# Three layer norms: rows split into two bf16 pieces and turned by the DMA engines instead of TensorE

## The chip, the cores and the metric

The kernel runs on one core of a Trainium2 chip. Times are microseconds on the device. The metric is the time of one execution, median over runs. A core has TensorE (PE, matrix products, writes PSUM), VectorE (DVE), ScalarE (ACT), GpSimd (POOL), SyncE (SP, whose queue issues most DMAs) and 16 DMA engines.

## The reference, cut to what matters

```python
def _layernorm(x, axis=-1, eps=1e-05):
    m = jnp.mean(x, axis=axis, keepdims=True)
    v = jnp.var(x, axis=axis, keepdims=True)
    return (x - m) / jnp.sqrt(v + eps)
...
    x = x + _L0_attn_ref(_layernorm(x, axis=-1), ...)    # state space block
    x = x + _L0_xattn_ref(_layernorm(x, axis=-1), ctx_512, ctx_512, ...)
    x = x + _L0_ffn_ref(_layernorm(x, axis=-1), ...)     # mixture of experts
    x = x + _L1_attn_ref(_layernorm(x, axis=-1), ...)    # grouped-query attention
    x = x + _L1_xattn_ref(_layernorm(x, axis=-1), ctx_512, ...)   # latent attention
    x = x + _L1_ffn_ref(_layernorm(x, axis=-1), ...)     # gated feed-forward, 1408 wide
```

x has 16 x 128 tokens (2048) of 512 float32 values. Before each of the six layers every token's row is normalised to mean 0 and variance 1. The fourth, fifth and sixth norm (n3, n4 and n5 in the kernel's names, which count from 0) are those that the change touches.

## The kernel before, in words

x stays in SBUF as the tile X: 16 token tiles of 128 tokens (on the partitions) by 512 values. The stages run one after the other, with a barrier of all engines between them. The products of the last three stages contract over the 512 values, so their operand has to have the values on the partitions: each norm writes its result transposed, as zh and zl, two bf16 tiles of 128 x 4 x 2048, high piece and low piece (z minus the high piece); products are made of three bf16 matmuls (lines 1062 to 1064).

stage_norm (line 1067) does this. ln_stats_dve and ln_stats_act (lines 141 to 172) take the statistics of all 16 tiles: 16 bn_stats operations on VectorE, some small ones, and a root on ScalarE. Then a loop goes over the 16 tiles, two buffers deep. For a tile, VectorE normalises (norm, line 1123, writes z in float32, called n_z in the trace), TensorE transposes its four 128 x 128 blocks into a PSUM bank (line 1156), ScalarE copies the bank to the high piece (high, line 1146), VectorE subtracts the high piece from the bank into the low piece (low, line 1128). VectorE's order is norm of tile i, then low of tile i - 1. norm of tile i waits for the transposes of tile i - 2, the transposes of tile i for low of tile i - 2, which frees the bank. `staggered` writes such orders out: each part has a lag in tiles, some turns are peeled and the rest becomes a loop with registers.

What a norm's block does beside this differs:
- n3 (stage_gqa): first_loads on SyncE brings two tables and the first weights (3.5 MB); prepare on GpSimd makes a mask and tables and then splits the weights into bf16 pieces in 8 pieces of 896 columns (split_piece, lines 1755 and 1757), two operations each, GpSimd's last work of the block.
- n4 (stage_latent): first_loads loads the first head's weights, a table, wk, and 16 blocks wo (256 KB each, four buffers, line 2187), each waiting for the combination three before it (c_ps). `beside` adds three parts to the loop: combine on TensorE (wk by wo of one head into a bank of its own, line 2194), comb_high on ScalarE (line 2200), comb_low on VectorE (line 2206). GpSimd has nothing to do.
- n5 (stage_ffn): first_loads brings scales and two weight chunks; first_splits on GpSimd splits both (lines 2491 to 2496).

Of the kernel before, what the change touches and what calls it, by code (L numbers as in the profile page):

```python
# [10 lines left out]
ALU = mybir.AluOpType  # L11
ACT = mybir.ActivationFunctionType
AX = mybir.AxisListType
F32 = mybir.dt.float32
BF16 = mybir.dt.bfloat16
# [4 lines left out]
P = 128  # L20
NT = 16
D = 512
KD = D // P
LN_EPS = 1e-5
# [18 lines left out]
class Steps:  # L43
# [11 lines left out]
    def wait(self):  # L55
        self.eng.wait_ge(self.sem, self.base + self.n)
# [40 lines left out]
def at(ap, i):  # L97

    if isinstance(i, int):
        return ap[:, i, :]  # L100
    return ap[:, bass.ds(i, 1), :].rearrange("p a b -> p (a b)")


def col(ap, i):

    return ap[:, i:i + 1] if isinstance(i, int) else ap[:, bass.ds(i, 1)]
# [62 lines left out]
def ln_stats_act(act, var, var_ready, std_ready, n_ready):  # L169

    act.wait_ge(var_ready, n_ready)
    act.activation(var[:, 3, :], var[:, 2, :], ACT.Sqrt).then_inc(std_ready, 1)
# [996 lines left out]
            staggered(pe, NT, [(0, transpose)] + ([(1, logits)] if gate else []) + beside_t(pe), peel=NT if beside else 2)  # L1169


def stage_route(c, d, lg, zeros_out):


# [3 lines left out]
    nc = c.nc  # L1178
# [7 lines left out]
    with ExitStack() as tmp, nc.Block() as block:  # L1186
# [23 lines left out]
        s, a_ready, eq_ready, eq_low = sem("steps"), sem("aff_ready"), sem("eq_ready"), sem("eq_lower_ready")  # L1210
# [509 lines left out]
def stage_gqa(c, d):  # L1720
# [4 lines left out]
    nc = c.nc  # L1725
# [11 lines left out]
    with ExitStack() as keep:  # L1737
        zh = c.sb("g1_zh", [P, KD, NT * P], BF16, ctx=keep)
        zl = c.sb("g1_zl", [P, KD, NT * P], BF16, ctx=keep)
        tmp = keep  # L1740
# [20 lines left out]
        with ExitStack() as early:  # L1761
            tab = c.sb("g1_tab", [P, 2, DH1], ctx=early)
            ln = c.sb("g1_ln", [P, 4, DH1], ctx=early)
            bs = c.sb("g1_bias_sin", [P, H5, DH1], ctx=early)
            t_in, tsteps, m0, m_ok = sem("tables_loaded"), sem("table_steps"), sem("mask_zeroed"), sem("mask_ready")

            def first_loads(sp):
                sp.dma_start(tab[:], d["rope"]).then_inc(t_in, 16)
                sp.dma_start(ln[:], d["qk_ln"]).then_inc(t_in, 16)
                load_set(sp, 0)  # L1770

            def prepare(g):
                g.memset(mask[:], 0.0).then_inc(m0, 1)
                g.wait_ge(m0, 1)

                g.affine_select(out=mask[:], in_=mask[:], compare_op=ALU.is_ge, fill=-1e30, base=0,
                                pattern=[[0, HS], [-1, P]], channel_multiplier=1).then_inc(m_ok, 1)

                step = Steps(g, tsteps)
                g.wait_ge(t_in, 32)  # L1780
                cos, sin = tab[:, 0, :], tab[:, 1, :]
                for h0, n, w, b in ((0, HS, ln[:, 0, :], ln[:, 1, :]), (HS, 1, ln[:, 2, :], ln[:, 3, :])):
                    hh = slice(h0, h0 + n)
                    step(g.tensor_tensor(WC[:, hh, :], repeated(w, n), repeated(cos, n), ALU.mult))
                    step(g.tensor_tensor(RB[:, hh, :], repeated(b, n), repeated(cos, n), ALU.mult))
                    for a in range(2):
                        step(g.tensor_tensor(WS[:, hh, a::2], repeated(w[:, 1 - a::2], n), repeated(sin[:, a::2], n), ALU.mult))
                        step(g.tensor_tensor(bs[:, hh, a::2], repeated(b[:, 1 - a::2], n), repeated(sin[:, a::2], n), ALU.mult))
                step.wait()
                step(g.tensor_tensor(flat(RB[:]), flat(RB[:]), flat(bs[:]), ALU.add))  # L1790
                g.wait_ge(w_in, 32)
                for j in range(PIECES):
                    split_piece(g, 0, j, 0, lambda ap: ap[:, j * NPC:(j + 1) * NPC])

            stage_norm(c, "n3", zh, zl, early_sync=first_loads, early_gpsimd=prepare)
        raw = c.sb("g1_raw", [P, 2, H5 * DH1], ctx=tmp)
        rc = c.sb("g1_rc", [P, H5 * DH1], ctx=tmp)
        rsn = c.sb("g1_rs", [P, H5 * DH1], ctx=tmp)
# [347 lines left out]
def stage_latent(c, d):  # L2146
# [3 lines left out]
    nc = c.nc  # L2150
# [8 lines left out]
    with ExitStack() as keep:  # L2159
# [16 lines left out]
        with ExitStack() as early:  # L2176
            wk, wo = c.sb("l1_wk", [P, NH2, DC2], ctx=early), c.sb("l1_wo", [P, 4, D], ctx=early)
            wk_in, wo_in = sem("wk_loaded"), [sem(f"wo_loaded_{s}") for s in range(4)]
            c_ps, ch_ready, cl_ready = (sem(x) for x in ("comb_psum", "ch_ready", "cl_ready"))

            def first_loads(sp):
                load_head(sp, 0)
                sp.dma_start(tab[:], d["rope_q"]).then_inc(t_in, 16)
                sp.dma_start(wk[:], d["w_kckv"].rearrange("h k d -> k h d")).then_inc(wk_in, 16)
                for h in range(NH2):
                    wait(sp, c_ps, h - 3)
                    sp.dma_start(wo[:, h % 4, :], d["w_lo"][h * P:(h + 1) * P]).then_inc(wo_in[h % 4], 16)

            def combine(pe):
                def f(h, s):  # L2190
                    pe.wait_ge(wk_in, 16)
                    pe.wait_ge(wo_in[h % 4], (h // 4 + 1) * 16)
                    wait(pe, cl_ready, h - 1)
                    pe.matmul(bank(c, 4 + h % 2), wk[:, h, :], wo[:, h % 4, :], start=True, stop=True).then_inc(c_ps, 1)
                return (1, f)

            def comb_high(act):
                def f(h, s):
                    act.wait_ge(c_ps, h + 1)
                    act.activation(at(ch, h), bank(c, 4 + s), ACT.Copy).then_inc(ch_ready, 1)  # L2200
                return (1, f)

            def comb_low(dve):
                def f(h, s):
                    dve.wait_ge(ch_ready, h + 1)
                    dve.tensor_tensor(at(cl, h), bank(c, 4 + s), at(ch, h), ALU.subtract).then_inc(cl_ready, 1)
                return (2, f)

            stage_norm(c, "n4", zh, zl, early_sync=first_loads, beside=(comb_low, comb_high, combine))
        wh, wl = sb("wh", [P, 3, W_HEAD], BF16), sb("wl", [P, 3, W_HEAD], BF16)  # L2210
        hkh, hkl = sb("hkh", [P, 2, 512], BF16), sb("hkl", [P, 2, 512], BF16)
        kr = sb("kr", [DR2, 4, 512])
# [255 lines left out]
def stage_ffn(c, d):  # L2468
# [3 lines left out]
    nc = c.nc  # L2472

    def sem(s):
        return c.sem("ff_" + s)

    with ExitStack() as keep:
# [29 lines left out]
            for e in range(2):  # L2507
                split(g, e, e)

        stage_norm(c, "n5", zh, zl, early_sync=first_loads, early_gpsimd=first_splits)  # L2510
        sl, hf = c.sb("ff_silu", [P, 2, 512], ctx=keep), c.sb("ff_h", [P, 2, 512], ctx=keep)
        hh, hl = c.sb("ff_hh", [P, 2, 512], BF16, ctx=keep), c.sb("ff_hl", [P, 2, 512], BF16, ctx=keep)
        g_ps, u_ps, sl_ready, hf_ready, hh_ready, hl_ready, y_done = (
# [4 lines left out]
        with nc.Block() as block:  # L2518
            @block.sync
            def _(sp):  # L2520
                def load(i, s):
                    sp.wait_ge(wl_ready, i + 1)
                    load_chunk(sp, i + 2, s)

                staggered(sp, FC - 2, [(0, load)])
                for g in range(NB):
                    sp.wait_ge(y_done, (U - NB + g + 1) * 4)
                    sp.dma_start(d["out"][g * 4:(g + 1) * 4].rearrange("b t d -> t b d"), c.X[:, g * 4:(g + 1) * 4, :]).then_inc(stored, 16)
                sp.wait_ge(stored, NB * 16)
# [149 lines left out]
```

## Time and profile before

| | us |
|---|---|
| median of 3 runs (3870.98 to 3871.88) | 3871.68 |
| the profiled execution's own time | 3870.51 |
| its span, first to last instruction | 3868.8 |
| n3: statistics from 1623, loop from 1636.13, next stage from | 1669.27 |
| n4: statistics from 2552, loop from 2565.80, next stage from | 2597.86 |
| n5: statistics from 3466, loop from 3488.05, next stage from | 3515.07 |

Times within the span count from its start. A row of a timeline gives the start, the duration, the engine, the line, the operation, the tile written and those read, the number of such in a row, and in brackets how long the engine was idle before and what ended that. Busy time of TensorE is that of pipelined matmuls. PEclk is the granted clock as a share of 2.4 GHz.

### The profile page before, as it was taken

To read this page: it belongs to the slowest core of one execution; us is meant where nothing else is said; L and a number is where in the kernel's file an instruction comes from. 1 tells how busy PE (TensorE), PEld (TensorE's weight loads), DVE (VectorE), ACT (ScalarE), POOL (GpSimd) and SP (SyncE) were. 2 spreads that over 40 slices of the span, in tenths; PEclk is the share of its full clock that TensorE was granted. 3 is DMA by queue.
4 is the path that set the end of the run, shared out by engine and by line. 5 is a ranking of instruction groups with operands and counts; after the bars stand their busy time and mean duration, and the time that the engine had idled before them with its cause. 6 is when DMAs were issued, how large, how long until landed. Compare 5 with 4: busy or idle time off the path is not lost. (4 is left out here: it accounts for less than half of the span.)

```text
span 3868.8 us, 61974 instructions
## 1 busy us (share of the span) xinstructions
PE 3244.1 (84%) x17538; PEld 2011.6 (52%) x17538; DVE 2858.2 (74%) x4632; ACT 1533.1 (40%) x2546; POOL 1769.6 (46%) x1168
## 2 busy tenths in 40 slices
PE   3389973899898446789898989959999999978999
PEld 1168841688575423356565656625555555544444
DVE  5789967899776563579888888866777777775555
ACT  3577735677343121133232323334444444432111
POOL 1289932899311045244344342206665666641221
PEclk9689986899899568889999999979999999998999
DMA  3100011000201163210101000020000000000001
GB/s 123 44 1 0 0 44 44 1 0 0 60 19 39 75 211 80 91 39 1 38 0 38 0 0 0 0 87 17 17 8 16 16 16 16 8 19 25 24 24 43
DMA packets 56662, 124.52 MB, mean 32 GB/s; under 512 B 9580, under 2 KB 19292, under 8 KB 53888
## 3 DMA queue, kind: packets, MB, share of 16 engines
q1 hardware_dynamic: 50368, 113.64, 8.3%
q0 software_dynamic: 3920, 8.44, 1.1%
q10 hardware_dynamic: 2288, 1.34, 0.1%
q8 instruction: 48, 0.79, 0.1%
q14 instruction: 38, 0.31, 0.0%
HBM read 102.76 MB, written 20.64 MB: 32 GB/s over the span
## 5 line engine op out<-in xcount | busy, mean ns | idle before, releaser
L709 DVE TENSOR_TENSOR_SCAN X<-wq_in,pair 128x1024 f32<-128x1024 f32 x256 | 562.4, 2264 | 49.5 <-ACT wq_in L674 24.5
L751 POOL TENSOR_TENSOR X<-X,cbc 128x1024 f32<-128x1024 f32 x256 | 539.8, 2137 | 22.8 <-DVE X L709 19.9
L803 PE MATMUL pair<-X,ident_f 128*128 128x256 f32 x2048 | 486.8, 381 | 14.4 <-POOL X L751 14.4
L803 PEld LDWEIGHTS pair<-X,ident_f 128*128 128x128 f32 x2048 | 371.5, 191 | 64.6 <-POOL X L751 19.9
L674 ACT ACTIVATE wq_in<-dt,A 128x508 f32 (+1 forms) x512 | 325.3, 707 | 131.7 <-DVE X L709 131.5
L2331 POOL TENSOR_TENSOR l_yl<-l_A,l_yh 128x512 bf16<-128x512 f32 x192 | 222.1, 1157 | 275.4 <-ACT l_yh L2298 275.4
L1858 POOL TENSOR_TENSOR g_rstd<-g_var,minus_half 128x5 f32<-128x5 f32 x64 | 102.2, 1597 | 518.6 <-DVE g_var L1963 518.6
L1062 PE MATMUL pair<-g_wh,g_zh 128*128 (+2 forms) x768 | 267.3, 348 | 24.8 <-POOL g_wl L1757 23.0
L2360 DVE SCALAR_TENSOR_TENSOR X<-pair,l_rsum,X 128x512 f32 (+1 forms) x256 | 190.4, 746 | 106.4 <-PE pair L1064 106.4
L1063 PE MATMUL pair<-g_wl,g_zh 128*128 (+2 forms) x768 | 267.1, 348 | 0.0
L1064 PE MATMUL pair<-g_wh,g_zl 128*128 (+2 forms) x768 | 267.1, 348 | 0.0
L2325 POOL TENSOR_TENSOR l_A<-l_A,l_B 128x512 f32<-128x512 f32 x192 | 241.1, 1270 | 53.2 <-DVE l_B L2351 53.1
L792 PE MATMUL pair<-b_diag,dtuT 128*128 128x256 bf16 x1024 | 156.9, 277 | 13.8 <-DVE X L709 11.4
L1156 PE MATMUL pair<-ident_f,n_z 128*128 128x128 f32 x256 | 63.4, 402 | 101.3 <-DVE n_z L1123 101.2
L1062 PE MATMUL pair<-ff_zh,ff_wh 128*128 (+1 forms) x352 | 134.5, 382 | 1.8 <-PEq L1079 1.8
L2351 DVE TENSOR_TENSOR l_A<-pair,l_tab 128x512 f32<-128x512 f32 x192 | 131.5, 685 | 5.6 <-POOL l_yl L2331 1.6
L1063 PE MATMUL pair<-ff_zl,ff_wh 128*128 (+1 forms) x352 | 134.5, 382 | 0.0
L1064 PE MATMUL pair<-ff_zh,ff_wl 128*128 (+1 forms) x352 | 134.4, 382 | 0.0
L2494 POOL TENSOR_TENSOR ff_wh<-ff_wf,zero 128x1536 bf16<-128x1536 f32 x11 | 30.2, 2748 | 227.4 <-PE pair L1064 227.3
L2351 DVE TENSOR_TENSOR l_B<-pair,l_tab 128x512 f32<-128x512 f32 x192 | 130.9, 682 | 3.3 <-PE pair L1064 3.3
L792 PEld LDWEIGHTS pair<-b_diag,dtuT 128*128 128x128 bf16 x1024 | 99.6, 99 | 57.8 <-DVE X L709 15.5
L1853 POOL TENSOR_TENSOR g_rs<-g_raw,g_wsin 128x320 f32<-128x320 f32 x128 | 126.3, 1005 | 0.0
(415 smaller groups left out, 8343.3 us busy)
## 6 DMA issues: line engine op xcount, KB each, us to landing
l_wf<-in_w_latent SPq DMA_DIRECT2D x16, 768.0 KB, 4.2
g_wf<-in_w_qkv SPq DMA_DIRECT2D x4, 2560.0 KB, 8.9
ff_wf<-in_ff_w SPq DMA_DIRECT2D x11, 768.0 KB, 4.3
cbc<-c_rows SPq DMA_DIRECT2D x8, 1024.0 KB, 7.4
ex_wf<-in_ex_w SPq DMA_DIRECT2D x8, 1024.0 KB, 5.9
ex_kept<-kept_counts SPq DMA_DIRECT2D x7, 1024.0 KB, 8.0
expert_sums<-moe_zeros SPq DMA_DIRECT2D x1, 4864.0 KB, 14.7
w_in_f<-in_w_in SPq DMA_DIRECT2D x1, 4096.0 KB, 13.4
```

The lines of the kernel that those rows point to most:

```text
L674: ins = act.activation(out[:, :, n, 1:], src[:, :, 1:], ACT.Exp, scale=col(at(c.A, i), nq * SN + n))
L709: dve.tensor_tensor_scan(hst[:, k % RING, :], a, PR[k % 2][:], 0.0, ALU.mult, ALU.add).then_inc(h_ready, 1)
L751: g.tensor_tensor(hst[:, k % RING, :], hst[:, k % RING, :], cbc[:, nq, b0 * SN * P:(b0 + 2) * SN * P], ALU.mult).then_inc(hc_ready, 1)
L792: ins = pe.matmul(out[:, :, hh * HP:(hh + 1) * HP], dtuT[:, s, (b0 + b) * 2 + hh, :], bdiag[:, b0 + b, hh, nq * SN:(nq + 1) * SN, :], star ...
L803: ins = pe.matmul(out, c.ident_f[:], src[:, :, n, :], start=False, stop=(nq == NST // SN - 1 and p == 1 and n == SN - 1))
L1062: pe.matmul(out, lh, rh, start=start, stop=False)
L1063: pe.matmul(out, lh, rl, start=False, stop=False)
L1064: return pe.matmul(out, ll, rh, start=False, stop=stop)
L2325: g.tensor_tensor(A[:, n, :], A[:, n, :], B[:, n, :], ALU.add).then_inc(y_ready, 1)
L2331: g.tensor_tensor(yl[:, s * NQC + n, :], A[:, n, :], yh[:, s * NQC + n, :], ALU.subtract).then_inc(yl_ready, 1)
L2351: ins = dve.tensor_tensor(rows(buf[:, chunk, :]), src, repeated(tab[:, which, chunk, :], 4), ALU.mult)
L2360: dve.scalar_tensor_tensor(xt, b_out[j % 2], at(rsum, i % 4)[:, j:j + 1], xt, ALU.mult, ALU.add).then_inc(x_done, 1)
```

## The change

A new function stage_norm_rows takes the place of stage_norm for n3, n4 and n5. VectorE normalises a tile as before. ScalarE copies z from SBUF to a bf16 high piece and VectorE subtracts it from z into a bf16 low piece, both still with tokens on the partitions, in zp, four tiles deep. SyncE waits for the low piece and issues two transposing copies of 128 x 512, one for each piece, that write zh and zl; their semaphores (one for each of the four buffers) let ScalarE overwrite the buffer, and SyncE waits for all of them at the end. TensorE and PSUM have no part in it. All loops are written out in full (peel=NT). norm of tile i waits for low of tile i - 2. In n4 the 16 loads of wo move from SyncE's queue to GpSimd's, since SyncE's is now taken by the copies.

```diff
--- before.py
+++ after.py
@@ -1167,6 +1167,75 @@
             staggered(pe, NT, [(0, transpose)] + ([(1, logits)] if gate else []) + beside_t(pe), peel=NT if beside else 2)
+def stage_norm_rows(c, name, zh, zl, early_sync=None, early_gpsimd=None, beside=None):
+    nc = c.nc
+    def sem(s):
+        return c.sem(f"{name}_{s}")
+    with ExitStack() as tmp, nc.Block() as block:
+        z = c.sb(f"{name}_z", [P, 2, D], ctx=tmp)
+        zp = c.sb(f"{name}_pieces", [P, 4, 2, D], BF16, ctx=tmp)
+        var_ready, std_ready, steps = sem("var_ready"), sem("std_ready"), sem("ln_steps")
+        z_ready, hi_ready, lo_ready = sem("z_ready"), sem("zh_ready"), sem("zl_ready")
+        turned = [sem(f"transposed_{s}") for s in range(4)]
+        beside_v, beside_s, beside_t = ((lambda eng, f=f: [f(eng)]) if f else (lambda eng: []) for f in beside or (None,) * 3)
+        @block.sync
+        def _(sp):
+            if early_sync:
+                early_sync(sp)
+            for i in range(NT):
+                sp.wait_ge(lo_ready, i + 1)
+                for w, ap in enumerate((zh, zl)):
+                    sp.dma_start_transpose(ap[:, :, i * P:(i + 1) * P], zp[:, i % 4, w, :]).then_inc(turned[i % 4], 16)
+            for s in range(4):
+                sp.wait_ge(turned[s], NT // 4 * 32)
+        if early_gpsimd:
+            @block.gpsimd
+            def _(g):
+                early_gpsimd(g)
+        @block.vector
+        def _(dve):
+            step = Steps(dve, steps)
+            ln_stats_dve(dve, step, lambda t: at(c.X, t), c.st[:], c.var[:], std_ready, var_ready,
+                         c.mean[:], c.rstd[:], NT, 1, LN_EPS)
+            def norm(i, s):
+                wait(dve, lo_ready, i - 1)
+                dve.tensor_scalar(z[:, s, :], at(c.X, i), col(c.mean, i), col(c.rstd, i),
+                                  ALU.subtract, ALU.mult).then_inc(z_ready, 1)
+            def low(i, s):
+                dve.wait_ge(hi_ready, i + 1)
+                dve.tensor_tensor(zp[:, i % 4, 1, :], z[:, s, :], zp[:, i % 4, 0, :], ALU.subtract).then_inc(lo_ready, 1)
+            staggered(dve, NT, [(0, norm), (1, low)] + beside_v(dve), peel=NT)
+        @block.scalar
+        def _(act):
+            ln_stats_act(act, c.var[:], var_ready, std_ready, 1)
+            def high(i, s):
+                act.wait_ge(z_ready, i + 1)
+                wait(act, turned[i % 4], i // 4 * 32)
+                act.activation(zp[:, i % 4, 0, :], z[:, s, :], ACT.Copy).then_inc(hi_ready, 1)
+            staggered(act, NT, [(0, high)] + beside_s(act), peel=NT)
+        if beside:
+            @block.tensor
+            def _(pe):
+                staggered(pe, NT, beside_t(pe), peel=NT)
 def stage_route(c, d, lg, zeros_out):
@@ -1792,7 +1861,7 @@
                 for j in range(PIECES):
                     split_piece(g, 0, j, 0, lambda ap: ap[:, j * NPC:(j + 1) * NPC])
-            stage_norm(c, "n3", zh, zl, early_sync=first_loads, early_gpsimd=prepare)
+            stage_norm_rows(c, "n3", zh, zl, early_sync=first_loads, early_gpsimd=prepare)
         raw = c.sb("g1_raw", [P, 2, H5 * DH1], ctx=tmp)
         rc = c.sb("g1_rc", [P, H5 * DH1], ctx=tmp)
         rsn = c.sb("g1_rs", [P, H5 * DH1], ctx=tmp)
@@ -2182,9 +2251,11 @@
                 load_head(sp, 0)
                 sp.dma_start(tab[:], d["rope_q"]).then_inc(t_in, 16)
                 sp.dma_start(wk[:], d["w_kckv"].rearrange("h k d -> k h d")).then_inc(wk_in, 16)
+            def output_loads(g):
                 for h in range(NH2):
-                    wait(sp, c_ps, h - 3)
-                    sp.dma_start(wo[:, h % 4, :], d["w_lo"][h * P:(h + 1) * P]).then_inc(wo_in[h % 4], 16)
+                    wait(g, c_ps, h - 3)
+                    g.dma_start(wo[:, h % 4, :], d["w_lo"][h * P:(h + 1) * P]).then_inc(wo_in[h % 4], 16)
             def combine(pe):
                 def f(h, s):
@@ -2206,7 +2277,7 @@
                     dve.tensor_tensor(at(cl, h), bank(c, 4 + s), at(ch, h), ALU.subtract).then_inc(cl_ready, 1)
                 return (2, f)
-            stage_norm(c, "n4", zh, zl, early_sync=first_loads, beside=(comb_low, comb_high, combine))
+            stage_norm_rows(c, "n4", zh, zl, early_sync=first_loads, early_gpsimd=output_loads, beside=(comb_low, comb_high, combine))
         wh, wl = sb("wh", [P, 3, W_HEAD], BF16), sb("wl", [P, 3, W_HEAD], BF16)
         hkh, hkl = sb("hkh", [P, 2, 512], BF16), sb("hkl", [P, 2, 512], BF16)
         kr = sb("kr", [DR2, 4, 512])
@@ -2507,7 +2578,7 @@
             for e in range(2):
                 split(g, e, e)
-        stage_norm(c, "n5", zh, zl, early_sync=first_loads, early_gpsimd=first_splits)
+        stage_norm_rows(c, "n5", zh, zl, early_sync=first_loads, early_gpsimd=first_splits)
         sl, hf = c.sb("ff_silu", [P, 2, 512], ctx=keep), c.sb("ff_h", [P, 2, 512], ctx=keep)
         hh, hl = c.sb("ff_hh", [P, 2, 512], BF16, ctx=keep), c.sb("ff_hl", [P, 2, 512], BF16, ctx=keep)
         g_ps, u_ps, sl_ready, hf_ready, hh_ready, hl_ready, y_done = (
```

## Rows read from the trace of the kernel before

**Rows 1.** The page: busy times of the whole span.

```profile
PE 3244.1 (84%) x17538; PEld 2011.6 (52%) x17538; DVE 2858.2 (74%) x4632; ACT 1533.1 (40%) x2546; POOL 1769.6 (46%) x1168
```

**Rows 2.** Windows: the loops of the fourth, fifth and sixth norm.

```profile
core 0: us, PE busy (x) PEld busy (x) DVE busy (x) ACT busy (x) POOL busy (x), PEclk, DMA share, GB/s
1636.13:1669.27 33.14, 17.83 (x64) 11.46 (x64) 29.74 (x32) 9.55 (x16) 29.34 (x16) 0.50 0.00 0
2565.80:2597.86 32.06, 26.31 (x96) 12.74 (x96) 28.03 (x48) 19.11 (x33) 0.00 (x0) 0.92 0.33 99
3488.05:3515.07 27.02, 16.65 (x64) 11.58 (x64) 17.85 (x32) 9.55 (x16) 0.00 (x0) 0.50 0.00 0
```

**Rows 3.** Timeline, fourth norm (start us, us, what): a tile, the end.

```profile
1650.68 1.86 POOL L1755 TENSOR_TENSOR g_wh<-g_wf,zero 128x896 bf16<-128x896 f32 x1
...
1651.06 1.12 PE L1156 MATMUL pair<-ident_f,n_z 128*128 128x128 f32 x4 [0.83 <-DVE n_z L1123]
1651.10 0.69 DVE L1128 TENSOR_TENSOR g_zl<-pair,g_zh 128x512 f32 x1
1651.70 1.12 DVE L1123 TENSOR_SCALAR n_z<-X,ln_mean,ln_rstd 128x512 f32 x1
...
1664.15 1.95 POOL L1757 TENSOR_TENSOR g_wl<-g_wf,g_wh 128x896 bf16<-128x896 f32 x1
...
1668.30 0.69 DVE L1128 TENSOR_TENSOR g_zl<-pair,g_zh 128x512 bf16<-128x512 f32 x1 [1.14 <-ACT g_zh L1146]
...
1669.31 0.59 PE L1062 MATMUL pair<-g_wh,g_zh 128*128 128x512 bf16 x1 [1.77 <-PEq L1079]
```

**Rows 4.** Groups by line, GpSimd, 1634 to 1669 us.

```profile
L1757 POOL TENSOR_TENSOR g_wl<-g_wf,g_wh 128x896 bf16<-128x896 f32 x8 | 15.6, 1946 | 0.6
L1755 POOL TENSOR_TENSOR g_wh<-g_wf,zero 128x896 bf16<-128x896 f32 x8 | 14.7, 1835 | 0.0
```

**Rows 5.** Groups by line, VectorE, loops of the fourth and sixth norm.

```profile
L1123 DVE TENSOR_SCALAR n_z<-X,ln_mean,ln_rstd 128x512 f32 (+1 forms) x16 | 19.9, 1252 | 0.0
...
L1128 DVE TENSOR_TENSOR ff_zl<-pair,ff_zh 128x512 f32 (+1 forms) x16 | 11.0, 689 | 8.9 <-ACT ff_zh L1146 8.9
L1123 DVE TENSOR_SCALAR n_z<-X,ln_mean,ln_rstd 128x512 f32 (+1 forms) x16 | 8.5, 539 | 0.0
```

**Rows 6.** Timeline, statistics of the sixth norm beside GpSimd's split.

```profile
3477.07 3.09 POOL L2496 TENSOR_TENSOR ff_wl<-ff_wf,ff_wh 128x1536 bf16<-128x1536 f32 x1
3477.51 2.69 DVE L155 TENSOR_TENSOR ln_var<-ln_stats 128x16 f32<-128x16 f32 x1
...
3481.51 2.78 POOL L2494 TENSOR_TENSOR ff_wh<-ff_wf,zero 128x1536 bf16<-128x1536 f32 x1
3481.59 2.73 DVE L160 TENSOR_TENSOR ln_var<-ln_var 128x16 f32<-128x16 f32 x1
```

**Rows 7.** Timeline, ends of the sixth and of the fifth norm.

```profile
3514.11 0.69 DVE L1128 TENSOR_TENSOR ff_zl<-pair,ff_zh 128x512 bf16<-128x512 f32 x1 [0.16 <-ACT ff_zh L1146]
...
2568.16 1.92 PE L2194 MATMUL pair<-l_wo,l_wk 128*128 128x512 f32 x2
...
2596.24 0.60 ACT L2200 ACTIVATE l_ch<-pair 128x512 bf16<-128x512 f32 x1 [0.42 <-PE pair L2194]
```

**Rows 8.** One tile's operations: ff_hh in the last stage (ns min/median/max).

```profile
L2547 ACT ACTIVATE ff_hh<-ff_h x44: 629/629/630, 3523.7 to 3854.4; 128x512 bf16<-128x512 f32 x44
L2564 DVE TENSOR_TENSOR ff_hl<-ff_h,ff_hh x44: 691/693/2749, 3524.4 to 3855.1; 128x512 bf16<-128x512 f32 x44
```

**Rows 9.** DMA issues: KB each, median us to landing.

```profile
token_rows<-n_z SPq DMA_DIRECT2D x16, 256.0 KB, 2.1
...
kept_counts<-kept_count SPq DMA_DIRECT2D x1, 56.0 KB, 1.6
```

**Rows 10.** Operations of token_rows: SyncE's time to issue one DMA.

```profile
L1102 SPq DMA_DIRECT2D token_rows<-n_z x16: 332/333/1212, 1261.6 to 1298.3; - x16
```

**Rows 11.** DMA queue, 1021 to 1230 us: packets, MB, share.

```profile
q1 hardware_dynamic: 10203, 6.12, 10.5%
```

## The prediction, made before the changed kernel was run

> **What bounds the kernel now.** I read the page first, for the weight of each engine [rows 1]: TensorE is busy for 84% of the span, but the change touches none of the long stages, only three norms in front of them, so the share says little and each norm has to be read alone. The windows of the three loops over 16 tiles [rows 2] sum to 92.2 us, 2.4% of the span; that is all that can be won. Each stage ends at a barrier, so in each norm the question is which engine comes last.
>
> *Fourth norm.* The timeline shows two things side by side [rows 3]. The transposes run four to a tile in 1.12 us. GpSimd splits the next stage's weights all along, in 16 operations of 1.89 us on average (15.6 + 14.7 us over 16) [rows 4], the last one ending at 1664.15 + 1.95 = 1666.1. VectorE's last subtraction ends at 1669.0. So GpSimd alone allows a gain of 2.9 us here and no more. The normalising operation on VectorE takes 1252 ns beside GpSimd and 539 ns without it [rows 5]. At 1651.70 it starts, GpSimd's operation ends at 1652.54, and it ends at 1652.82 [rows 3]: it waits for GpSimd to finish and then needs 0.28 us. The subtraction that reads PSUM keeps its 0.69 us all the while.
>
> *Fifth norm.* GpSimd is idle, VectorE is busy for 28.0 of 32.1 us with three operations a tile [rows 2]: VectorE is the bound, at 1.8 us a tile. Its loop ends with the last comb_low, behind the ScalarE copy of 2596.24, at 2597.6 [rows 7].
>
> *Sixth norm.* VectorE is busy for 17.9 of 27.0 us [rows 2], 8.9 us of its idle time wait for ScalarE [rows 5]; the loop goes round VectorE, TensorE and ScalarE with two PSUM banks. It starts at 3488.05 and ends at 3514.8 [rows 7]: 26.8 us.
>
> **The change, part by part.**
> 1. *Removed: 192 transposes in float32, and PSUM.* They leave the chain. In the sixth norm a tile then costs VectorE one normalisation (0.54) and one subtraction (0.69); two following operations overlap by about 0.08 each as the starts in the loop show (1651.10 to 1651.70 for a 0.69 us operation) [rows 3], so about 1.1 us a tile. ScalarE's copy from SBUF is 0.63 us [rows 8] and fits beside it. The fifth norm keeps comb_low: 1.1 + 0.6 = about 1.7 us a tile.
> 2. *The subtraction moves from PSUM to SBUF.* By itself this costs nothing: 0.693 us for the same operation on SBUF operands against 0.689 [rows 5, 8]. Its worst case is 2.749 us [rows 8], and the statistics of the sixth norm show what this is: tiny two-operand SBUF operations of VectorE take 2.69 and 2.73 us, each ending with the GpSimd operation beside it [rows 6]. The Trainium skill states this as a rule (SBUF — State Buffer, Who interferes with whom): a VectorE instruction with two SBUF inputs and a GpSimd instruction that reads SBUF exclude each other, and the second to issue waits for the first to end; the trace agrees, with those 2.69 and 2.73 us. In the fourth norm VectorE then has two blocked operations a tile where it had one. Each GpSimd operation lets one pass, so a tile costs two of them: 2 x (1.89 - 0.28) + 0.28 + 0.69 = 4.2 us. GpSimd's 16 take 16 x 1.61 + 8 x 0.28 + 8 x 0.69 = 33.5 us and end at 1635.5 + 33.5 = 1669.0, when 8 of the 16 tiles are done. Without this exclusion the fourth norm would end with the copies at 1636.13 + 2.0 + 41.6 + 0.8 = 1680.5, and the sum below would be 10 us smaller.
> 3. *Added: 32 transposing copies a norm, 96 in all, on SyncE's queue,* T us each. No row shows one. Lower bound: SyncE needs 0.33 us to issue any DMA [rows 10]. Upper bound: four 128x128 blocks one after the other, each as slow as the smallest landing, 1.6 us [rows 9], T = 6.4. Between them: a copy writes 4 x 128 = 512 runs of 256 bytes, 32 for each of 16 DMA engines. The nearest row is the queue's short-packet stretch [rows 11]: 10.5% of 16 x 209 us for 10203 packets of some 0.6 KB is 34 ns each, so 1.1 us. SyncE issues one block's worth of 128 rows in 0.33 us [rows 10], so 1.3 us if four blocks cost it four times that. The two go on side by side; I take the longer, **T = 1.3**, an estimate. Two copies a tile, 2.6 us, are then longer than VectorE's 1.1 or 1.7.
> 4. *Start and tail.* The first copy waits for a tile's normalisation, high piece and subtraction: 0.54 + 0.63 + 0.69, about 2.0 us. The last one's landing, 2.1 us from issue [rows 9], leaves 0.8 us after its 1.3 on the queue; nothing covers it, since SyncE waits for it before the barrier.
> 5. *New wait on ScalarE:* the high piece of tile i waits for both copies of tile i - 4. Behind it on ScalarE is comb_high, and for that wait comb_low and the next combination; in the fifth norm all slow down to the copies' pace, at no extra cost.
> 6. *Output loads move from SyncE to GpSimd.* 16 issues leave a queue that now needs its time; GpSimd has 0.00 us of other work there [rows 2]. A load has three tiles of at least 1.7 us from its release to its use, against 2.1 us for a transfer of that size [rows 9]. Cost zero; were the cover gone, up to a us a tile, in that stage alone.
> 7. *TensorE's clock.* The fourth and sixth loops run at a granted 0.50 although transposes keep TensorE busy for 54 and 62% [rows 2], and the first matmul behind is slow already (0.59 us) [rows 3]; without transposes it can be no lower. In the fifth the clock was 0.92 at 82% busy; with only the combinations left it may fall, and two of them then take 1.92 us [rows 7], under 2.6. I take zero, within 2 us.
> 8. *Loops written out in full:* fewer register steps; zero.
>
> **Sum,** against the profiled run (span 3868.8, own time 3870.5; the median 3871.7 is 1.2 above it, and the sum is put on the median):
> - sixth: 3488.05 + 2.0 + 32 x 1.3 + 0.8 = 3532.4, against 3514.8: +17.6
> - fifth: 2565.80 + 2.0 + 41.6 + 0.8 = 2610.2, against 2597.6: +12.6
> - fourth: 8 tiles by 1669.0, then 8 x 2.6 + 0.8 = 21.6 more, against 1669.0: +21.6
>
> Together +51.8 us: **3924 us**, 1.3% slower.
>
> **Rivals.**
> *Fast copies (T under 0.8).* For it: plain DMAs are issued in 0.33 us. Against: none of those writes 512 short runs. At T = 0.33 VectorE sets the pace: sixth 2.0 + 15 x 1.1 + 2.1 = 20.6 us, -6.1; fifth -2; fourth 8 x 1.1 + 2.1 = +10.9 behind GpSimd's end. Sum +2.8: 3874. At T = 0.7 the sixth is at 2.0 + 22.4 + 1.4 = 25.8 us (-1.0), the fifth at -2, the fourth at 8 x 1.4 + 1.4 = +12.6: +9.6, 3881. The Trainium skill (Advanced Engine Details and Errata, X-Bar Transpose (TRN2)) has transposing DMAs at 350 to 400 GB/s, which for 128 KB is 0.33 to 0.37 us; no row here shows it. Chance 17%, of it 11% within 0.2%.
>
> *Faster.* As before, and GpSimd does not hold up the second VectorE operation in the fourth norm (it would pass in the gap in which the normalisation does). The fourth norm then comes out even, the others at -8.1: 3864. It decides at T below 0.55 and a subtraction under 1 us beside the split. Against it: rows 6. Chance 5%.
>
> *Slow copies: the blocks go through one after the other,* T from 2.5 to 6.4. For it: a DMA of 56 KB already takes 1.6 us. Against: much of that is latency, which following transfers overlap. At 6.4 the 32 copies of a norm take 204.8 us: 3 x 204.8 + 6 - 91.5 = +529, 4401 (2.0 us of start a norm, less the 91.5 us that the three loops take now); at 4.0 the sum is 3 x 128 + 6 - 91.5 = +298, 4170. The Trainium skill (VectorE: DVE Perf Modes, The three transpose paths) lists one 128x128 block of bf16 at 1309 ns by DMA against 390 ns on TensorE; four in series would make 5.2 us, and the sum some 4290. Chance 26%, half of it beyond 4.0.
>
> **How the numbers follow.** The forecast (T of 0.8 to 2.5) has 52%. About 0.2%, or 7.7 us, is what a measurement can tell. Faster 5%; within 11%; slower 52 + 26 + 6 = 84%. The range runs from 3872, which leaves out the faster case and a little of the fast one, to 4170, which leaves out the slowest 13%.
>
> **What would show it.** SyncE's queue busy or waiting on DMA through all three loops; issue-to-issue 1.3 us (0.33 or over 2.5 for the rivals); ScalarE's high piece waiting for landings; the fourth norm's subtraction at some 1.9 us beside the split and 0.69 after it, GpSimd's last operation ending about 3 us later than now relative to the stage's start. The forecast is wrong if VectorE, not the queue, is last in the sixth norm, or if the copies take several us.

## The result, and the profile after

The changed kernel takes 3927.7 us (median of 4 runs, 3926.4 to 3930.2) against 3871.8 before: ratio 1.0146, interval 1.013 to 1.0162. It is 56 us slower; 52 were forecast. The profiled execution has a span of 3924.6 us. The page first (rows 1 have its first lines of before; DMA packets were 56662, q1's share 8.3%):

```profile
span 3924.6 us, 61085 instructions
...
PE 3190.0 (81%) x17094; PEld 1983.6 (51%) x17346; DVE 2864.9 (73%) x4632; ACT 1533.1 (39%) x2546; POOL 1779.5 (45%) x1184
...
DMA packets 107864, 137.12 MB, mean 35 GB/s; under 512 B 61804, under 2 KB 71516, under 8 KB 105088
...
q1 hardware_dynamic: 100288, 122.04, 9.5%
q0 software_dynamic: 5200, 12.64, 1.5%
```

TensorE has lost 54 us of work, VectorE works 7 us longer, ScalarE as long as before, and the DMA engines move 12.6 MB more in nearly twice as many packets. The packets added are short ones (under 512 bytes: 9580 before, 61804 now). The windows of the three loops, from the first normalisation to the stage behind, the fourth norm's in two parts; the last line is the part of the sixth norm from its first copy on (busy time of each engine, then granted clock, DMA share, GB/s):

```profile
core 0: us, PE busy (x) PEld busy (x) DVE busy (x) ACT busy (x) POOL busy (x), PEclk, DMA share, GB/s
1634.98:1668.00 33.02, 0.00 (x0) 0.00 (x0) 32.72 (x18) 5.66 (x9) 31.21 (x16) 0.50 0.29 54
1668.00:1693.15 25.15, 0.00 (x0) 0.00 (x0) 8.82 (x15) 4.40 (x7) 0.00 (x0) 0.50 0.49 96
2592.27:2638.24 45.97, 24.20 (x32) 7.11 (x32) 27.77 (x48) 18.20 (x33) 6.73 (x12) 0.69 0.75 160
3521.58:3571.57 49.99, 0.00 (x0) 0.00 (x0) 23.89 (x32) 10.07 (x16) 5.18 (x2) 0.50 0.42 84
3527.75:3571.57 43.82, 0.00 (x0) 0.00 (x0) 17.75 (x29) 8.85 (x15) 0.00 (x0) 0.50 0.47 96
```

Beside [rows 2] the loops of the fifth and sixth norm have gone from 32.1 and 27.0 us to 46.0 and 50.0. VectorE's busy time in the fifth is the same (27.8). In the sixth it is 6.0 us longer, as the first two normalisations take 5.55 us together beside GpSimd's split; from the first copy on it is busy for 17.8 of 43.8 us and idle for the rest. The tile of the pieces says who waits (min/median/max ns; SPq is SyncE's queue, and the last lines of such an answer are waits and landings):

```profile
L1231 ACT ACTIVATE n_pieces<-n_z x48: 613/629/631, 1636.4 to 3560.4; 128x512 bf16<-128x512 f32 x48
L1220 DVE TENSOR_TENSOR n_pieces<-n_z,n_pieces x48: 676/691/2162, 1638.3 to 3561.1; 128x512 bf16<-128x512 f32 x48
L1198 SPq DMA_TRANSPOSE g_zh<-n_pieces x16: 1189/1262/1329, 1640.5 to 1688.9; - x16
...
L1198 SPq DMA_TRANSPOSE l_zh<-n_pieces x16: 1223/1267/1350, 2594.2 to 2633.9; - x16
...
L1198 SPq DMA_TRANSPOSE ff_zh<-n_pieces x16: 1233/1266/1268, 3527.8 to 3567.3; - x16
...
  DMA ff_zl<-n_pieces: 23.3, 12
...
DMA to landing us min/median/max: 2.4/2.5/5.5
```

A transposing copy holds SyncE's queue for 1.27 us, whichever norm it is in, and lands 2.5 us after its issue. 32 copies of 1.27 and a gap of 0.04 are 41.9 us; in the sixth norm they take the queue from 3527.8 to 3569.9. The fourth norm's timeline shows the other cost:

```profile
1656.41 2.21 POOL L1826 TENSOR_TENSOR g_wl<-g_wf,g_wh 128x896 bf16<-128x896 f32 x1
1656.91 1.19 SPq L1198 DMA_TRANSPOSE g_zh<-n_pieces  x1
1656.92 1.98 DVE L1215 TENSOR_SCALAR n_z<-X,ln_mean,ln_rstd 128x512 f32<-128x512 f32 x1
1658.15 1.26 SPq L1198 DMA_TRANSPOSE g_zl<-n_pieces  x1
1658.58 1.85 POOL L1824 TENSOR_TENSOR g_wh<-g_wf,zero 128x896 bf16<-128x896 f32 x1
1658.82 2.16 DVE L1220 TENSOR_TENSOR n_pieces<-n_z,n_pieces 128x512 bf16<-128x512 f32 x1
1658.93 0.63 ACT L1231 ACTIVATE n_pieces<-n_z 128x512 bf16<-128x512 f32 x1 [3.47 <-DVE n_z L1215]
1660.51 2.21 POOL L1826 TENSOR_TENSOR g_wl<-g_wf,g_wh 128x896 bf16<-128x896 f32 x1
1661.01 1.19 SPq L1198 DMA_TRANSPOSE g_zh<-n_pieces  x1
...
1664.61 2.21 POOL L1826 TENSOR_TENSOR g_wl<-g_wf,g_wh 128x896 bf16<-128x896 f32 x1
...
1690.17 1.27 SPq L1198 DMA_TRANSPOSE g_zl<-n_pieces  x1
1693.15 0.39 SPq L1816 DMA_DIRECT2D g_wf<-in_w_qkv  x1
```

VectorE's normalisation starts at 1656.92 and takes 1.98 us: GpSimd's operation beside it ends at 1658.62, and 0.28 us later the normalisation ends. The subtraction starts at 1658.82 and takes 2.16 us: GpSimd's ends at 1660.43, the subtraction 0.55 later. One of them passes for each GpSimd operation, so a tile takes 4.1 us (1656.91 to 1661.01), and SyncE's queue is idle for 1.6 of them. GpSimd ends at 1666.8. The copies then run back to back to 1691.4, and the stage ends at 1693.2, when the last has landed.

GpSimd's operations wait too: the one that starts at 1660.51 takes 2.21 us where it took 1.95 before [rows 3].

By blocks, each from its first DMA to the first work of the stage behind it, read the same way in both traces:

| | before | after | change | recorded sum |
|---|---|---|---|---|
| up to the fourth norm | 1622.9 | 1621.6 | -1.3 | 0 |
| fourth norm | 46.4 | 71.6 | +25.2 | +21.6 |
| attention and preparation behind it | 882.5 | 887.6 | +5.1 | 0 |
| fifth norm | 46.1 | 57.4 | +11.3 | +12.6 |
| latent attention | 867.9 | 867.4 | -0.5 | 0 |
| sixth norm | 49.3 | 66.0 | +16.7 | +17.6 |
| feed-forward | 353.7 | 353.0 | -0.7 | 0 |

### The profile page after: what moved, and what is told of

The parts are those of the page before. It is cut to its first block and busy times, and to the rows that moved or that the text cites. A ratio compares the mean times of both kernels' runs of the same rounds, so it can differ in the third digit from the quotient of the medians.

```text
span 3924.6 us, 61085 instructions
## 1 busy us (share of the span) xinstructions
PE 3190.0 (81%) x17094; PEld 1983.6 (51%) x17346; DVE 2864.9 (73%) x4632; ACT 1533.1 (39%) x2546; POOL 1779.5 (45%) x1184
## 2 busy tenths in 40 slices
DMA packets 107864, 137.12 MB, mean 35 GB/s; under 512 B 61804, under 2 KB 71516, under 8 KB 105088
## 5 line engine op out<-in xcount | busy, mean ns | idle before, releaser
L1062 PE MATMUL pair<-g_wh,g_zh 128*128 (+2 forms) x735 | 256.1, 348 | 98.4 <-PEq L1183 73.8
L1062 PEld LDWEIGHTS pair<-g_wh,g_zh 128*128 (+1 forms) x768 | 76.1, 99 | 150.2 <-issue 102.8
L1064 PE MATMUL pair<-ff_zh,ff_wl 128*128 (+1 forms) x331 | 126.1, 381 | 0.1
## 6 DMA issues: line engine op xcount, KB each, us to landing
expert_sums<-moe_zeros SPq DMA_DIRECT2D x1, 4864.0 KB, 14.7
```

Source lines behind the costliest of these rows:

```text
L1062: pe.matmul(out, lh, rh, start=start, stop=False)
L1064: return pe.matmul(out, ll, rh, start=False, stop=stop)
```

## The experiments

All times are medians; ratios are to the kernel before on the same chip, with a 95% interval. Edits are to the changed kernel unless said otherwise, and cut to the lines that matter.

### One norm at a time back on TensorE

```diff
-            stage_norm_rows(c, "n3", zh, zl, early_sync=first_loads, early_gpsimd=prepare)
+            stage_norm(c, "n3", zh, zl, early_sync=first_loads, early_gpsimd=prepare)
```

and the same for n4 (with its output loads back on SyncE's queue) and n5.

> The fourth norm alone goes back to TensorE and PSUM; the fifth and sixth stay on the copies. Theory A (the shares read from the two traces: the block of the fourth norm +25.2 us, and +5.1 us in the attention stage behind it, where TensorE's granted clock stays lower for longer) gives 3927.7 - 25.2 - 5.1 = 3897.4, some 25.6 us over the kernel before. Theory B (the recorded sum: only the norm's block changes, by 21.6 us, and the 5.1 us behind it are chance) gives 3906.

> The fifth norm alone goes back to TensorE, and its 16 output loads back to SyncE's queue. Theory A (shares of the traces: the block is 11.4 us longer, 13.9 in the loop less 2.5 in the statistics) gives 3927.7 - 11.4 = 3916.3. Rival: the statistics' 2.5 us were chance, and the loop is worth 13.9: 3913.8. A third, that the copies of three norms are worth 16 to 20 us each, gives 3910.

> The sixth norm alone goes back to TensorE. Theory A (the block is 16.7 us longer in the trace, 17.6 in the recorded sum; nothing behind it changes) gives 3911. Rival: as behind the fourth norm, the stage that follows has lost some 5 us to a lower granted clock: 3906.

Measured: fourth back 3901.6 (1.0076, 1.0059 to 1.0093), fifth back 3911.1 (1.0098, 1.0081 to 1.0114), sixth back 3903.8 (1.008, 1.0063 to 1.0097): 26, 17 and 24 us less than the changed kernel. Each of the three is a loss by itself. The three add up to 67 where the whole is 56; the runs of one such kernel spread over 4 to 8 us, so the shares are good to some 4 us each, and the traces are the better measure.

With the fourth norm back its block is 46.5 us, as before, and the attention behind it 882.2: the 5 us come back with the norm, so theory A holds for the trace, though the median, 4 us above it, is between the two. But in the run with the fifth norm back, in which the fourth is still on copies, the attention takes 882.3 too. The 5 us do not follow from the fourth norm alone.

With the fifth back, the median is between the rival and the third forecast, and does not tell the three apart. With the sixth back, 3903.8 lies below both forecasts. The trace does not bear out the rival, a slower stage behind: the feed-forward takes 352.8 us with the norm back and 353.0 in the changed kernel. Its profile was of the slowest of the four runs (3909.9), so where the rest of the median's 24 us was saved is open.

The blocks of all profiles of this document give the shares with their scatter. The fourth is 46.3 to 47.3 us with TensorE (six profiles) and 71.6 to 73.3 with the copies of the change (three, without added work for TensorE). The fifth is 43.2 to 46.2 against 57.3 to 59.9, six each. The sixth is 46.6 to 49.7 with TensorE as before (three) and 65.8 to 66.3 with the copies (six).

### The 5 us behind the fourth norm: TensorE's clock

```diff
+        if name == "n3":
+            @block.tensor
+            def _(pe):
+                for i in range(NT):
+                    pe.wait_ge(z_ready, i + 1)
+                    for k in range(8):
+                        pe.transpose(bank(c, k // 4)[:, k % 4 * P:(k % 4 + 1) * P], c.ident_f[:], c.ident_f[:])
```

> The changed kernel with eight float32 transposes of the identity a tile on TensorE in the fourth norm, paced by the normalisation and read by nobody. Clock theory: the attention stage's lost 5.1 us come from TensorE having stood idle for 70 us before it, so they come back: 3922.6, and its first 30 us show the granted clock of the kernel before (0.60, then 1.00). Rival (something else in the stage start, or chance): 3927.7, within 1 us, with the clock as in the changed kernel or not.

Measured: 3925.1 (1.0135, 1.0118 to 1.0151), between the two forecasts; by the trace the attention behind it takes 887.4, as in the changed kernel, and its clock starts no higher. The forecast of the clock theory fails for these eight transposes. The windows of the attention's start in the changed kernel (0 to 5, 5 to 10, 15 to 20 and 20 to 25 us after it) show where the time is: the granted clock starts at 0.50 and falls a second time.

```profile
1693.15:1698.15 5.00, 4.96 (x12) 1.81 (x13) 0.00 (x0) 0.00 (x0) 0.00 (x0) 0.50 0.79 247
1698.15:1703.15 5.00, 5.00 (x31) 3.11 (x30) 2.58 (x13) 1.45 (x4) 0.63 (x1) 0.91 1.02 411
1708.15:1713.15 5.00, 3.69 (x16) 2.79 (x17) 3.34 (x16) 2.05 (x3) 2.62 (x3) 0.61 0.01 3
1713.15:1718.15 5.00, 5.00 (x23) 2.58 (x22) 4.53 (x10) 1.71 (x4) 1.00 (x2) 0.70 0.00 0
```

The first and the last two of these windows with the eight transposes a tile:

```profile
1696.60:1701.60 5.00, 5.00 (x13) 1.86 (x13) 0.00 (x0) 0.07 (x1) 0.00 (x0) 0.50 0.85 301
1711.60:1716.60 5.00, 4.14 (x17) 2.94 (x18) 3.31 (x15) 2.05 (x3) 3.06 (x3) 0.57 0.01 3
1716.60:1721.60 5.00, 5.00 (x26) 2.84 (x25) 4.12 (x9) 2.16 (x4) 0.56 (x1) 0.75 0.00 0
```

And the last two with the fifth norm back, where the second fall is missing:

```profile
1714.20:1719.20 5.00, 4.62 (x29) 3.10 (x30) 3.50 (x10) 2.80 (x6) 4.21 (x3) 1.00 0.01 3
1719.20:1724.20 5.00, 4.95 (x34) 3.42 (x33) 4.86 (x20) 2.14 (x6) 0.19 (x1) 1.00 0.00 0
```

The second run keeps TensorE busy through nearly the whole loop:

```diff
+                for i in range(9):
+                    pe.wait_ge(z_ready, i + 1)
+                    turn(22)
+                for i in range(7, NT - 1):
+                    pe.wait_ge(turned[i % 4], (i // 4 + 1) * 32)
+                    turn(14)
+                turn(8)
```

turn(n) makes n transposes of the identity, as above.

> The changed kernel with TensorE turning the identity through nearly the whole loop of the fourth norm (22 float32 transposes for each of the first nine tiles, then 14 for each tile whose copies have landed), read by nobody. The eight transposes a tile of the earlier run left TensorE at 0.56 in that loop and the second fall of the clock, 15 to 25 us into the attention stage, was still there. Theory (the fall depends on how busy TensorE was before the stage): the clock is near 1.00 in the loop, the fall is gone, the attention stage with what follows takes 882 us in place of 887.2, and the whole some 3922. Rival (it depends on where the stage's own pause of TensorE falls, not on the loop): the fall stays or moves, 886 to 887 us, and 3925 to 3928.

Measured: 3922.9 (1.0126, 1.0109 to 1.0142), with the attention at 883.0. Its first ten us now run at a granted 1.00, and the second fall is there but shorter: one window of 5 us at 0.67, where the changed kernel has two at 0.61 and 0.70.

```profile
1711.11:1716.11 5.00, 5.00 (x21) 2.39 (x20) 3.96 (x7) 1.13 (x3) 3.13 (x3) 0.67 0.00 0
```

So the theory has the time right (about 882 and 3922) and the fall wrong: it is not gone. The 22 transposes a tile before the stage give back 4.6 us; eight a tile do not.

That the 5 us are a matter of the clock can be read from all fourteen profiles. Take the first 40 us of the attention in windows of 5 us, and add up 5 x (1 - granted clock). This is 2.0 us before, 6.4 in the changed kernel, 5.8 with the sixth norm back, 1.7 with the 22 transposes, and 1.6 to 6.3 in the others. The attention's length less this sum is 880.2 to 881.4 us in every one, while the length itself goes from 882.0 to 887.6. Of eight profiles with the fourth norm on copies six have a second fall, of six with it on TensorE none has. What starts it is not settled.

### The fourth norm without GpSimd's split

```diff
                 for j in range(PIECES):
-                    split_piece(g, 0, j, 0, lambda ap: ap[:, j * NPC:(j + 1) * NPC])
+                    g.memset(tick[:, 0:1], 0.0).then_inc(wh_ready, 1)
...
```

The kernel leaves out the split of the first set of weights: both pieces are zeroed once, before the tables, so the attention's first set computes with zeros.

> Leaves out the split of the first set's weights in the fourth norm's block (GpSimd zeroes both pieces before the statistics end and only signals; set 0 of the attention computes with zero weights). Lock theory: VectorE's two operations on SBUF each wait for one GpSimd operation, 4.1 us a tile for seven tiles; without the split the copies set the pace from the first tile, 32 x 1.31 = 41.9 us from about 1637, and the stage ends near 1680.5 instead of 1693.2: 12.7 us less, 3915. VectorE's subtraction takes 0.69 us throughout. Rival (the copies or SyncE set the pace of the first seven tiles too): no change, 3927.7.

Measured: 3913.0 (1.0105, 1.009 to 1.0121), 14.8 us less. By the trace this block is 10.9 us shorter, where 12.7 were forecast, and the attention 5.3, its second fall missing; since its first weights are zero here, only the block counts as a test. VectorE in the same loop, by the window from 1645 to 1683 us of that trace (columns as in the first table of windows):

```profile
1645.00:1683.00 38.00, 0.00 (x0) 0.00 (x0) 16.83 (x26) 7.55 (x12) 7.08 (x23) 0.50 0.52 99
```

The normalisation is back at 547 ns and the subtraction at 844 (0.69 once GpSimd's tables are done), where beside the split they took 1.98 and 2.16 us. The copies follow each other without a break from 1640.6 to 1682.9, and the stage behind starts at 1684.5. The lock theory stands: without the split the copies, not VectorE, set the pace of the first tiles too.

### What a transposing copy costs

```diff
-                for w, ap in enumerate((zh, zl)):
-                    sp.dma_start_transpose(ap[:, :, i * P:(i + 1) * P], zp[:, i % 4, w, :]).then_inc(turned[i % 4], 16)
+                sp.dma_start_transpose(zh[:, :, i * P:(i + 1) * P], zp[:, i % 4, :]).then_inc(turned[i % 4], 16)
```

Here zh is one tile, zz, that holds both pieces.

> zh and zl lie in one tile, and each tile of tokens takes one transposing copy of 128x1024 in place of two of 128x512. If the 1.27 us on SyncE's queue grow with the blocks turned (0.32 a block), the copy takes 2.54 us and nothing changes but 16 gaps of 0.04: 3927 in all, within 2 us. If a part f of it is paid per instruction, each norm saves 16 f (the fourth only 9 f): with f = 0.3 it is 3915, with f = 0.6 it is 3903. The slowest alternative: a copy of eight blocks spills some limit and takes longer than two of four.

Measured: 3888.5 (1.0046, 1.0031 to 1.0061): 39 us less than the changed kernel with the same bytes turned. The first alternative (the time grows with the blocks, 3927) is out. By the forecast's own rule, 16 f for each of two norms and 9 f for the fourth, f is 0.96 us.

```diff
-                    sp.dma_start_transpose(ap[:, :, i * P:(i + 1) * P], zp[:, i % 4, w, :]).then_inc(turned[i % 4], 16)
+                    for k in range(KD):
+                        sp.dma_start_transpose(ap[:, k, i * P:(i + 1) * P], zp[:, i % 4, w, k * P:(k + 1) * P]).then_inc(turned[i % 4], 16)
```

> Each copy of 128x512 is cut into four of 128x128, 384 copies in all. If the queue's time is 0.32 us a block with no fixed part, 3928 to 3940 (128 instructions a norm with gaps of 0.04 us more). If an instruction has a fixed part f, each norm is 96 f longer (the fourth some 54 to 96 f): f = 0.3 gives about 4010, and one block at 1.3 us (f = 1.0) gives about 4200.

Measured: 4278.1 (1.1051, 1.1031 to 1.1071), above every forecast: 350 us more for 288 instructions more, 1.22 us each. The fixed part is nearly all. The copies of one block, and of eight:

```profile
L1199 SPq DMA_TRANSPOSE ff_zh<-n_pieces x64: 1095/1233/1243, 3760.9 to 3917.9; - x64
...
DMA to landing us min/median/max: 2.2/2.4/4.9
```

```profile
L1197 SPq DMA_TRANSPOSE g_zz<-n_pieces x16: 1231/1278/1359, 1640.4 to 1678.8; - x16
L1197 SPq DMA_TRANSPOSE l_zz<-n_pieces x16: 1267/1690/5127, 2580.3 to 2612.4; - x16
L1197 SPq DMA_TRANSPOSE ff_zz<-n_pieces x16: 1286/1331/1392, 3506.5 to 3527.2; - x16
```

One block holds the queue for 1.23 us, four for 1.27, eight for 1.28 to 1.33 (1.69 in the fifth norm, whose output loads run beside them). Sixteen blocks, in the sixth norm alone, in the kernel before, with zh and zl laid out tile by tile:

```diff
+            for i in range(0, NT, 2):
+                sp.wait_ge(lo_ready, i + 2)
+                sp.dma_start_transpose(zh[:, i:i + 2].rearrange("p t a n -> p (t a) n"),
+                                       zp[:, i % 8:i % 8 + 2, :].rearrange("p t d -> p (t d)")).then_inc(turned[i // 2 % 4], 16)
```

> As the kernel before with the sixth norm on copies, but one copy of 128x2048 for two tiles of tokens (16 blocks), eight in all; zh and zl lie tile by tile. SyncE's time for one copy was 1.23 us at 1 block, 1.27 at 4, 1.33 at 8. Theory: only SyncE's issue is fixed, and the DMA engines, busy for 47% of 1.31 us per 4 blocks, need 0.154 us a block, 2.5 us for 16: the pace stays at 1.2 to 1.3 us a tile, SyncE's instruction takes about 1.4 us or is held to 2.5 by the engines, and the block is 1 to 3 us longer than with 128x1024 because the last copy starts a tile later and lands later: 3870. Rival: the engines are no bound (their busy share is mostly waiting), SyncE's time stays near 1.4 us, landing near 3.5 us: 3868.

```profile
L1197 SPq DMA_TRANSPOSE ff_zz<-n_pieces x8: 1989/2411/2540, 3492.2 to 3509.4; - x8
...
DMA to landing us min/median/max: 4.6/4.8/4.8
```

2.41 us now, and landing at 4.8 us, where copies of eight blocks land at 3.4: another limit has taken over. The windows of the loop with 8 blocks a copy and with 16 show which:

```profile
3488.79:3511.00 22.21, 0.00 (x0) 0.00 (x0) 17.75 (x29) 8.85 (x15) 0.00 (x0) 0.50 0.94 180
```

```profile
3490.00:3511.80 21.80, 0.00 (x0) 0.00 (x0) 17.51 (x31) 9.62 (x16) 0.00 (x0) 0.50 0.94 177
```

The 16 DMA engines are busy for 94% in both, at 177 to 180 GB/s; with four blocks a copy it was 47% and 96 GB/s. The Trainium skill (Advanced Engine Details and Errata, X-Bar Transpose (TRN2)) expects 350 to 400 GB/s of a transposing DMA. Here the engines are full at 180, and the measurement decides. The Trainium skill (VectorE: DVE Perf Modes, The three transpose paths) has 1309 ns for one 128x128 block by DMA. The trace is near it: one block holds the queue for 1.23 us here. But eight hold it for 1.33, so such a time is the price of an instruction, not of a block.

Measured for the whole: 3868.4 (0.9995, 0.9986 to 1.0004), and for the kernel before with only the sixth norm on copies of eight blocks:

> The kernel before with the sixth norm alone on transposing copies, one of 128x1024 a tile. From the profile of the kernel with wide copies everywhere: this block took 46.5 us there against 49.3 before, so 2.8 us less in all, 3868 to 3869. Rival: the copies' last landing and the blocked normalisation beside GpSimd cost what the loop gains: 3871.

3870.6 (0.9996, 0.9987 to 1.0005), nearer the rival's 3871. The sixth block takes 47.6 us with 16 blocks a copy and 47.7 with eight, against 49.3 in the profile before. That is no shown gain: the whole does not show it, and TensorE's block is 46.6 us in the profile with the sixth norm back. Theory (3870) and rival (3868) of the wider copy differed by 2 us, within the spread, and the median fell on the rival's side; the windows, with 2.41 us an instruction, decide for the theory.

### The output loads alone

In the kernel before, the 16 loads of wo go to GpSimd's queue.

> The kernel before with one part of the change: the 16 output loads of the fifth norm move from SyncE's queue to GpSimd's. The recorded working has them at zero: 3871.8. Rival: the statistics in front of the loop took 9.59 us in the changed kernel where they took 11.69 before, and if the loads on SyncE's queue are the reason the time falls by about 2 us, to 3869.8.

Measured: 3869.5 (0.9996, 0.9987 to 1.0005). The median is the rival's, but the interval holds both, and by the trace the fifth block takes 46.1 us as before, which speaks against the rival. The statistics' 2 us come and go in other runs too (the fifth block with TensorE is 43.2 to 46.2); no cost or gain of the move is shown.

### A version that beats both

The kernel before, with a copy of stage_norm four deep for the fourth and sixth norm, shown here as its difference from stage_norm. The transposes and the high piece use four PSUM banks in the same way, and all its loops are written out in full:

```diff
-                wait(dve, zT_ps, i - 1)
-                dve.tensor_scalar(z[:, s, :], at(c.X, i), col(c.mean, i), col(c.rstd, i),
+                wait(dve, zT_ps, i - 3)
+                dve.tensor_scalar(z[:, i % 4, :], at(c.X, i), col(c.mean, i), col(c.rstd, i),
...
-            staggered(dve, NT, [(0, norm), (1, low)] + ([(2, logits)] if gate else []) + beside_v(dve))
+            staggered(dve, NT, [(0, norm), (3, low)], peel=NT)
```

> The kernel before, on TensorE and PSUM, with the fourth and sixth norm's loop four PSUM banks and four z buffers deep, the subtraction three tiles behind the normalisation. If the sixth norm is bound by the two-bank loop round VectorE, TensorE and ScalarE, its tile falls from 1.64 to VectorE's 1.1 to 1.2 us: 7 to 8 us less. The fourth is bound by GpSimd's split, which ends 2.9 us before VectorE: 0 to 2.5 us less. Together 3861 to 3865. Rival: the loop is bound by ScalarE or TensorE (1.1 us for four transposes at the low clock) and gains 3 us or less: 3868.

Measured: 3855.4 (0.9956, 0.9943 to 0.997), better than forecast. One tile of its sixth norm, and the window of the loop:

```profile
3494.55 0.53 DVE L1213 TENSOR_SCALAR n_z<-X,ln_mean,ln_rstd 128x512 f32<-128x512 f32 x1
3494.77 0.60 ACT L1228 ACTIVATE ff_zh<-pair 128x512 bf16<-128x512 f32 x1 [0.46 <-PE pair L1238]
3495.00 0.68 DVE L1218 TENSOR_TENSOR ff_zl<-pair,ff_zh 128x512 bf16<-128x512 f32 x1
...
3495.14 0.66 PE L1238 MATMUL pair<-ident_f,n_z 128*128 128x128 f32 x4 [0.40 <-DVE n_z L1213]
3495.60 0.53 DVE L1213 TENSOR_SCALAR n_z<-X,ln_mean,ln_rstd 128x512 f32<-128x512 f32 x1
```

```profile
3487.00:3503.00 16.00, 10.55 (x58) 8.09 (x58) 14.69 (x28) 8.82 (x15) 0.00 (x0) 0.82 0.01 2
```

A tile takes 1.05 us (3494.55 to 3495.60) where it took 1.6, VectorE hardly waits (14.7 us busy of 16), and four transposes take 0.66 us, not 1.12, since the clock is up (0.82 over the window, 0.50 before). The sixth block is 37.6 us against 49.3, the fourth 46.3 against 46.4: there GpSimd's split takes as long as before. The rival, a loop bound by TensorE or ScalarE, is out for the sixth norm. More buffers and the higher clock came together, but at the low clock the transposes would still allow a tile in 1.12 us, so by this estimate the clock is worth about 1 us of the 11.7. The sixth norm alone gained more than the 7 to 8 us of the forecast. The fifth norm's block, which this edit leaves alone, was 2.7 us shorter in this profile; that part of the whole is chance.

## Why the prediction came out right, and where it did not

- *The norms' loops are bound by the queue of the copies* (parts 3 and 4): right in all three (in the fourth once the split is done), with SyncE's queue hardly ever idle from the sixth norm's first copy on, ScalarE waiting 23.3 us for landings there, and 1.31 us from issue to issue against 1.3.
- *T itself* was right for the wrong reason. Both ways to it scaled with the blocks, 0.33 us of issue for each or 34 ns for each short packet. The runs show neither: one block costs 1.23 us and eight 1.33. The engines' part is about 0.62 us a copy (47% of 1.31), not 1.1. For the copy of this change the number came out to 3% by luck; at another width it would have been wrong, by a factor of nearly 4 at one block and of 2 at eight. The slow rival, blocks one after the other, is excluded by the same runs. The fast rival lacked the fixed part.
- *The exclusion of VectorE and GpSimd* (part 2): right, 4.1 us a tile against 4.2, GpSimd's end 1.8 us later from the loop's start (31.8 us against 30.0) where about 3 were expected. Nine tiles were left then, not eight, which with the longer tail is most of the 3.6 us between 21.6 and 25.2.
- *The tail* (part 4): the last copy lands 2.5 us after its issue, not 2.1, and the stage behind starts 0.5 us after that.
- *The fifth norm*: loop +13.9 against +12.6; the statistics in front were 2.5 us shorter, which the scatter of this block in other profiles puts down to chance.
- *The sixth*: its first two normalisations meet GpSimd's second split, and the first copy comes 6.2 us after the start of the first, not 2.0. With the longer tail the loop is 23.0 us longer, not 17.6. In exchange the statistics had met less of the split and ended 6.2 us earlier in the block than before. Neither was in the sum. They nearly cancel, and it is luck that the block came within 0.9 us of it.
- *TensorE's clock* (part 7) was mis-sized: taken as zero within 2 us, it was 5.1 us behind the fourth norm. The stage starts at a granted 0.50 as before, but it stayed there for longer and fell once more.
- *The whole*: the 4 us by which the sum fell short of the measured 56 are these terms together (3.6 and 5.1 us more, 1.3, 0.9 and 2.5 less in the fifth, the sixth and the unchanged stages), so part of the closeness is cancellation.
- *The output loads* (part 6) and *the subtraction's operands* alone (part 2): zero, as said. GpSimd takes 0.54 to 0.69 us for an issue where SyncE took 0.33.

## What to carry to other kernels

A transposing copy from SBUF to SBUF pays about 1.2 us of queue for an instruction and next to nothing for a block up to eight: make it as wide as eight blocks, and count instructions, not bytes. Before work is moved off TensorE, see whether it is TensorE that binds: here a loop with two buffers was short of buffers, and two more buffers for z and two more PSUM banks, with the higher clock that came with them, took 11.7 us off the sixth norm's block. The subtraction on VectorE that reads PSUM kept its 0.69 us beside GpSimd's split; moved to two operands in SBUF it waited for the GpSimd operation beside it and took 2.16.

## What the runs showed of the hardware that was not expected

- The queue's time of a transposing copy (medians; eight blocks in the sixth norm): 1.23, 1.27, 1.33 and 2.41 us for 1, 4, 8 and 16 blocks of 128x128, landing after 2.4, 2.5, 3.4 and 4.8 us.
- The DMA engines are full (94%) at 177 to 180 GB/s of such copies.
- TensorE's granted clock fell again 15 to 25 us into a stage, in six of the eight profiles with the fourth norm on copies; with the longer stretch at 0.50 at the start it was worth up to 5 us; eight transposes a tile beforehand left it as it was, 22 shortened it.
